# A graph layer on one core: the recurrent cell's slot in another order, its relations as one pass of three bands, and the experts' weights in reading order

## The diff under test

In the cell, the second half's `hidden_new` comes before its `reset_gate` on TensorE, and the relations' product leaves `messages` and follows the third step of edges. The counts are laid in three bands of 32 partitions (high, low, high), the relation vectors too (high, high, low), and one f32r matmul over 96 partitions stands for the four-byte one; the low band of the counts is a new operation of VectorE, the second high band one of ScalarE. On VectorE `add_mix` moves to the slot's start, `add_gru` ahead of the first `blend`, and the second `candidate` and `blend` to either side of the third step. The constants `iota`, `base` and `shift` move into two tiles of `keep["red"]` that hold no sums. In the experts the weights are loaded and split in the order in which TensorE reads them, `order`, and the constants of the router and the biases are prepared behind the first of them.

```diff
@@ -1199,7 +1204,9 @@
                 edges(0, 0)
                 for s, weights in ((0, a["w_ihT"]), (1, a["w_hhT"])):
                     sp.dma_start(raw[s], weights.rearrange(feats, p=P)).then_inc(w_in[s], 16)
-                sp.dma_start(rel[:, :], a["rel"]).then_inc(c_in, 16)
+                sp.wait_ge(set_up, 2)
+                for band in range(0, STACK, BAND):
+                    sp.dma_start(rel[band:band + RELS, :], a["rel"]).then_inc(c_in, 16)
                 sp.dma_start(xT[0][:, :, :], d["xnT"][0]).then_inc(xT_in[0], 16)
                 sp.dma_start(col[:, :], a["gru_cols"]).then_inc(c_in, 16)
                 sp.dma_start(gate_b[:, :], a["gru_gate_cols"]).then_inc(c_in, 16)
...
@@ -1292,9 +1299,10 @@
                 def counts(n, sums):
 
                     pe.wait_ge(copied, n + 1)
+                    pe.wait_ge(counts_low, n + 1)
                     wait(pe, sum_done, sums)
                     for j in range(TPG):
-                        ins = pe.transpose(p_relT[:, j * P:(j + 1) * P], relc[:, j, :],
+                        ins = pe.transpose(p_relT[:, j * P:(j + 1) * P], relc[:, j, :].bitcast(F32),
                                            keep["ident"][:, :])
                     ins.then_inc(relT_mm, 1)
...
@@ -1306,9 +1314,14 @@
                             pe.matmul(p_red[:, b, j * P:(j + 1) * P], red[:, j, b * P:(b + 1) * P],
                                       keep["ident"][:, :], start=(j == 0), stop=False,
                                       skip_group_check=True)
+
+                def relations(n, after=False):
+
                     for b in range(KT):
-                        ins = pe.matmul(p_red[:, b, :], rel[:, b * P:(b + 1) * P], relT[:, :],
+                        ins = pe.matmul(p_red[:, b, :], rel3[:, b * P:(b + 1) * P], relT[:, :],
                                         start=False, stop=True, skip_group_check=True)
+                        if after and b == 0:
+                            ins.then_inc(super_done, 1)
                     ins.then_inc(red_mm, 1)
 
                 def products(to, n, u, b, sides, col0, done, after=False):
...
@@ -1357,8 +1370,9 @@
                     ins.then_inc(out_mm, 1)
 
                 counts(0, 0)
-                pe.wait_ge(c_in, 64)
+                pe.wait_ge(rel_split, 2)
                 messages(0)
+                relations(0)
                 pe.wait_ge(w_split, 2)
 
...
@@ -1372,7 +1386,8 @@
                         turn_back(g - 1, g + 1, after=present(g, 0))
                     if present(g, 1):
                         segment(super_c(i, u, 1))
-                    reset_gate(g, u, 1, after=present(g, 1))
+                    hidden_new(g, u, 1, after=present(g, 1))
+                    reset_gate(g, u, 1)
                     input_new(g, u, 1)
                     if not final(g):
                         counts(g + 1, g)
@@ -1381,7 +1396,8 @@
                         messages(g + 1)
                     if present(g, 2):
                         segment(super_c(i, u, 2))
-                    hidden_new(g, u, 1, after=present(g, 2))
+                    if not final(g):
+                        relations(g + 1, after=present(g, 2))
                     if present(g, 3):
                         segment(super_c(i, u, 3))
...
@@ -1408,8 +1425,9 @@
                     wait(act, red_mm, n)
                     act.activation(red[:, :, :], keep["red"][:, bass.ds(g * TPG, TPG), 0:D], ACT.Copy,
                                    scale=1.0 / PAIR)
-                    act.activation(relc[:, :, :], keep["red"][:, bass.ds(g * TPG, TPG), D:RW],
-                                   ACT.Copy).then_inc(copied, 1)
+                    counted = keep["red"][:, bass.ds(g * TPG, TPG), D:RW]
+                    act.activation(relc[:, :, 0:RELS], counted, ACT.Copy)
+                    act.activation(relc[:, :, 2 * BAND:2 * BAND + RELS], counted, ACT.Copy).then_inc(copied, 1)
 
                 def turned_counts(n):
...
@@ -1445,7 +1463,10 @@
                     act.activation(gn[:, :], gn[:, :], ACT.Tanh, bias=col[:, 2 * KT + b:2 * KT + b + 1]
                                    ).then_inc(tan, 1)
 
+                act.wait_ge(set_up, 2)
                 take(0, 0)
+                act.wait_ge(c_in, 96)
+                act.activation(rel3[:, :], rel[:, :], ACT.Copy).then_inc(rel_split, 1)
                 turned_counts(0)
                 for s in range(2):
...
@@ -1469,10 +1490,10 @@
                     reset_value(g, 1)
                     if not final(g):
                         turned_counts(g + 1)
+                    new_value(g, 1)
                     update_value(g, 1)
                     if not final(g):
                         high_r(g + 1)
-                    new_value(g, 1)
 
                 each_slot(act, slot)
                 act.wait_ge(redo_steps, REDO_STEPS)
...
@@ -1527,8 +1550,6 @@
                     visits = dve.snap(count, min_val=1, max_val=RT)
                     dve.wait_ge(edge_in[u], 16 * (i + 1))
                     wait(dve, super_done, c.n - (RING - 1))
-                    if q == 2:
-                        dve.wait_ge(copied, g + 2)
                     e = edge[u][:, q, :, :]
                     dve.tensor_tensor(msg[c.ring][:, :, 2 * D:MW],
                                       e[:, 2, :].unsqueeze(2).broadcast_to([P, SC, RELS]),
...
@@ -1549,6 +1570,11 @@
                     dve.wait_ge(added, dve.snap(visit) + 1)
                     dve.sem_inc(added_to, 1)
                     load_reach(c.n + 1)
+
+                def low_counts(n, g):
+                    dve.wait_ge(copied, n + 1)
+                    dve.tensor_tensor(relc[:, :, BAND:BAND + RELS], keep["red"][:, bass.ds(g * TPG, TPG), D:RW],
+                                      relc[:, :, 0:RELS].bitcast(F32), ALU.subtract).then_inc(counts_low, 1)
 
                 def first_late():
 
...
@@ -1577,7 +1603,11 @@
 
                 first_late()
                 load_reach(0)
-                dve.wait_ge(c_in, 64)
+                dve.wait_ge(rel_split, 1)
+                dve.tensor_tensor(rel3[2 * BAND:STACK, :], rel[2 * BAND:STACK, :],
+                                  rel3[2 * BAND:STACK, :].bitcast(F32), ALU.subtract).then_inc(rel_split, 1)
+                low_counts(0, 0)
+                dve.wait_ge(c_in, 96)
                 dve.tensor_tensor(gate_b[:, :], gate_b[:, :], col[:, 0:2 * KT], ALU.add
                                   ).then_inc(bias_sum, 1)
...
@@ -1637,36 +1667,43 @@
 
                 low_x(0, 0)
                 low_r(0)
-                dve.wait_ge(copied, 1)
 
                 def slot(g, u, i):
+                    if not zeroth(g):
+                        dve.wait_ge(mid_in, 32 * g)
+                        add_mix(g - 1)
                     candidate(g, 0)
                     segment(g, u, i, 0)
                     segment(g, u, i, 1)
+                    if not zeroth(g):
+                        add_gru(g - 1)
                     blend(g, u, 0)
-                    if not zeroth(g):
-                        dve.wait_ge(mid_in, 32 * g)
-                        add_mix(g - 1)
-                        add_gru(g - 1)
                     if not final(g):
                         low_x(g + 1, 1 - u)
+                        low_counts(g + 1, g + 1)
+                    candidate(g, 1)
                     segment(g, u, i, 2)
+                    blend(g, u, 1)
                     segment(g, u, i, 3)
                     if not final(g):
                         low_r(g + 1)
-                    candidate(g, 1)
-                    blend(g, u, 1)
 
                 each_slot(dve, slot)
                 add_last(dve.snap(visit), flushed)
                 dve.wait_ge(mid_in, 32 * (LAST + 1))
                 add_mix(LAST)
                 add_gru(LAST)
+                first = dve.value_load(redo[0:1, 0:1], min_val=0, max_val=GROUPS - 1)
+                at = dve.alloc_register("dve_redo")
+                dve.reg_mov(at, first)
                 redo_count = dve.value_load(redo[0:1, 1:2], min_val=1, max_val=GROUPS)
                 with dve.Fori(0, redo_count) as r:
...
@@ -1729,27 +1766,38 @@
         softmax_lo, zeroed = m.sem("softmax_lo"), m.sem("zeroed")
         SOFTMAX = 8
         ACC = 1 + NE
+        order = [(l, step - l) for step in range(NE + LAYERS - 1) for l in range(LAYERS)
+                 if 0 <= step - l < NE]
+        place = {le: n for n, le in enumerate(order)}
         n_w = LAYERS * NE
-        EARLY = 2
+        FIRST = 6
 
         with nc.Block() as block:
             @block.sync
             def _(sp):
                 sp.dma_start(x3[0][:, :, :], rows(d["all"], 0)).then_inc(x_in[0], 16)
+
+                def load_weights(n):
+                    l, e = order[n]
+                    sp.dma_start(raw[n % 4][:, :, :], a["w_experts"][l, e]).then_inc(raw_in[n % 4], 16)
+
+                load_weights(0)
```

(140 more changed lines are left out.)

## What the kernel has to compute

```python
xn = _layernorm(x)                                  # x: (12500, 256) f32
# the cell (_L0_gnn_ref), 200000 edges, sorted by dst
msg = xn[src] + relvectors[edge_type_16]            # 16 relations
red = segment_sum(msg, dst, num_segments=12500)
gi, gh = red @ w_ih.T + b_ih, xn @ w_hh.T + b_hh    # three parts each: r, z, n
r, z = sigmoid(i_r + h_r), sigmoid(i_z + h_z)
n = tanh(i_n + r * h_n)
gru = (1 - z) * n + z * xn
x = x + gru + _L0_mix_ref(xn)                       # linear attention and a feed-forward net
# the experts (_L0_ffn_ref), on f = _layernorm(x), eight experts of three 256x256 layers
w = softmax(f @ Wr + br)
h = relu(bn1(f @ W1[e] + b1[e])); h = relu(bn2(h @ W2[e] + b2[e]))
out = x + sum_e w[:, e] * (h @ Wo[e] + bo[e])
```

## Baseline

| | before |
|---|---|
| time, median of 3 runs | 4588.48 us (4580.8 to 4596.12) |
| profiled execution: time, span | 4593.59 us, 4591.8 us |
| busy in the span: PE, DVE, ACT, POOL | 4103.5, 2702.8, 1962.3, 1634.7 us |
| PE busy in 2100:2200, 2200:2300, 2300:2400 (cell) | 87.10, 84.35, 85.04 us |
| PE busy in 2700:2750, 2750:2800, 2800:2850, 2850:2900 (end of the cell, start of the experts) | 28.52, 19.63, 36.68, 44.65 us |
| PE busy in 3000:4590 (experts) | 1566.16 us |

### One profiled run, no edit

The page is one execution under the profiler, slowest core; times in us unless marked ns, Lnnn a source line. Parts: engine busy times, 40 slices in busy tenths (PEclk is TensorE's granted clock), DMA queues, the critical chain, the costliest instruction groups (busy, mean ns, idle before and its releaser), DMA issues. The chain is left out here.

```text
span 4591.8 us, 76230 instructions
## 1 busy us (share of the span) xinstructions
PE 4103.5 (89%) x21992; PEld 3200.5 (70%) x21993; DVE 2702.8 (59%) x6307; ACT 1962.3 (43%) x3094; POOL 1634.7 (36%) x1570
## 2 busy tenths in 40 slices
PE   0798899999999999788888876999999999999999
PEld 0455566666766666566666655888888888888888
DVE  8555456556556566455655545566565665656565
ACT  5443222222222222222222224666666666666666
POOL 2555577777777777445444400000000000000000
PEclk9999899999999999899999987999999999999999
DMA  7665344444444443344433322000000000000000
GB/s 246 205 195 183 104 131 134 127 132 127 128 129 124 124 132 113 108 129 124 127 120 119 115 74 70 19 10 19 10 19 19 10 19 10 19 19 10 19 10 17
DMA packets 249668, 407.95 MB, mean 89 GB/s; under 512 B 42424, under 2 KB 185056, under 8 KB 249440
## 3 DMA queue, kind: packets, MB, share of 16 engines
q0 software_dynamic: 75072, 205.10, 15.2%
q1 hardware_dynamic: 171520, 195.75, 13.1%
q10 hardware_dynamic: 2848, 4.19, 0.3%
HBM read 326.00 MB, written 78.91 MB: 88 GB/s over the span
## 5 line engine op out<-in xcount | busy, mean ns | idle before, releaser
L564 POOL DMA_INDIRECT mix_msg<-xn_pairs,mix_edge_b x1000 | 1030.2, 1030 | 353.5 <-issue 325.7
L2052 DVE TENSOR_TENSOR moe_act_lo<-moe_act,moe_act_hi 128x512 fp32r<-128x512 f32 (+1 forms) x800 | 540.1, 682 | 558.7 <-ACT moe_act_hi L1930 556.2
L1930 ACT ACTIVATE moe_act<-moe_ps_h,moe_shift,moe_scale 128x512 f32<-128x512 f32 (+1 forms) x800 | 619.3, 774 | 433.6 <-PE moe_ps_h L1772 376.8
L1930 ACT ACTIVATE moe_act_hi<-moe_ps_h,moe_shift,moe_scale 128x512 fp32r<-128x512 f32 (+1 forms) x800 | 611.6, 765 | 0.0
L1257 POOL DMA_INDIRECT gru_msg<-xn_pairs,gru_edge x364 | 381.3, 1048 | 420.3 <-PE gru_ps_gate L1323 155.9
L1772 PE MATMUL moe_ps_y<-moe_w_hi,moe_act_hi 128*128 128x256 f32 x1568 | 440.5, 281 | 5.4 <-DVE moe_x L2058 2.6
L1772 PE MATMUL moe_ps_y<-moe_w_lo,moe_act_hi 128*128 128x256 f32 x1568 | 437.9, 279 | 0.0
L1772 PE MATMUL moe_ps_y<-moe_w_hi,moe_act_lo 128*128 128x256 f32 x1568 | 437.4, 279 | 0.0
L598 PE MATMUL mix_ps_seg<-mix_msg,mix_hot 128*128 128x272 f16 x1428 | 344.3, 282 | 66.6 <-DVE mix_hot L945 47.8
L2065 DVE SCALAR_TENSOR_TENSOR moe_x<-moe_ps_y,moe_gate,moe_x 128x256 f32<-128x256 f32 x784 | 325.3, 476 | 130.4 <-PE moe_ps_y L1772 130.4
L1772 PE MATMUL moe_ps_h<-moe_f_hi,moe_w_hi 128*128 128x512 f32 (+1 forms) x800 | 325.1, 406 | 39.4 <-DVE moe_w_lo L1994 21.0
(11 more groups left out here) (236 smaller groups left out, 7822.9 us busy)
## 6 DMA issues: line engine op xcount, KB each, us to landing
mix_msg<-xn_pairs,mix_edge_b POOLq DMA_INDIRECT x1000
xn_turned<-mix_xT SPq DMA_DIRECT2D x26, 512.0 KB, 3.7
mix_xT<-xn_turned SPq DMA_DIRECT2D x26, 512.0 KB
mix_xn<-xn_rows SPq DMA_DIRECT2D x25, 512.0 KB, 4.3
gru_xT<-xn_turned SPq DMA_DIRECT2D x25, 512.0 KB, 3.5
gru_raw<-in_x SPq DMA_DIRECT2D x25, 512.0 KB, 3.8
gru_raw<-mid_rows SPq DMA_DIRECT2D x25, 512.0 KB, 4.9
all_rows<-gru_raw SPq DMA_DIRECT2D x25, 512.0 KB, 3.0
```

Source lines behind the costliest of these rows:

```text
L564: pool.indirect_dma_start(msg[c.ring][:, k, 0:2 * D], None, d["pairs"], bass.IndirectOffsetOnAxis(edge[c.u][:, c.q, 0, k:k + 1], 0)).then_ ...
L1930: ins = act.activation(t[:, b, 0:tiles * P], p_h[l][b][:, 0:tiles * P], ACT.Relu, scale=scale[:, l, c:c + 1], bias=shift[:, l, c:c + 1])
L2052: dve.tensor_tensor(act_lo[l][e % 2][:, b, 0:tiles * P], act_f[l][:, b, 0:tiles * P], act_hi[l][e % 2][:, b, 0:tiles * P].bitcast(F32), AL ...
```

## Timing with the edit

Change in run time: -3.5%.

The changed kernel takes 4426.34 us (median of 4, 4421.7 to 4434.55) beside 4589.13 us for the kernel before in the same rounds; the ratio is 0.9648, with a 95% interval from 0.9626 to 0.967. The difference is 163 us.

What follows compares the result with a forecast made beforehand. TensorE was taken to set the pace in the cell's slots, busy 84 to 87 us of every 100. Slot waits, relations, band set-up and experts summed as 4588 - 82 - 28 + 4 - 20 = 4462 us, range 4425 to 4505.

Steps and rivals of the forecast that it cites:

- The two waits of TensorE in every slot: Cell's slots: waits at hidden_new(g, 0) and the counts' transposes, 4.2 us a slot, shrink to nearly nothing; -82 us over 24 slots.
- The wait for one-hot tiles: Cell's slots: TensorE's wait, 17.8 us before, may grow with VectorE less ahead, so 3.4 us a slot is kept.
- The relations: TensorE's product in the cell: two f32r records replace four four-byte ones, -1.2 us a group, about -28 us.
- The small subtraction on VectorE: Cell, VectorE's added item for the bands: claimed to be off the path.
- The set-up of the bands: Longer set-up of the relations' bands: perhaps +4 us.
- The experts: Start of the experts: TensorE waits 23.4 us for router's and biases' preparation, 21.0 us for weights; 20 us taken as gained.

## Afterwards

### Why the prediction was right, and where it was not

It forecast 4462 us with a range from 4425 to 4505; the measured 4426.34 us lies 1.3 us inside the range's lower end. The direction and the main mechanism held, two terms were the wrong size, and one was missing. The numbers below that are said to be of 21 slots are read from the traces, in the same 21 slots in the middle of the cell.

**The main cause is the new order of the cell's slot.** With the old order put back in the changed kernel, and all else kept, it took 4577.47 us in place of 4426.34. With the relations and, in another kernel, the experts put back instead, the times were 4432.23 and 4459.94 us. These three losses, 151, 6 and 34 us, add up to more than the 163 us of the change, because the first and the second hang together: the bands of the relations brought 11.5 us in 21 slots of the new order and cost 14.4 us in those of the old.

- **The two waits of TensorE in every slot.** The prediction said that the wait at the slot's start (VectorE's second `candidate` stood late in its list) and the wait for the counts (`add_gru` stood behind `blend`) would shrink to nearly nothing. They were 49.0 and 40.7 us in 21 slots, and no such wait is left in those slots.
- **The wait for one-hot tiles.** It was to grow and leave 3.4 us a slot of the gain. It grew from 17.8 to 41.4 us in 21 slots, 1.1 us a slot; TensorE's idle time fell by 3.0 us a slot. Its longest pieces have a cause less general than "VectorE has less ahead": `blend(g, 1)`, 2.1 us, stood between the third and the fourth step of edges. Moved behind the fourth, the longest wait fell from 3.5 to 1.7 us, the total to 32.6 us, and the kernel took 4402.6 us. What holds the rest above the 17.8 us stays open.
- **The granted clock: the term that was missing.** The prediction counted a wait at its own length. But in the kernel before, behind half of the two kinds of waits, products of 512 columns started 0.43 us apart for some three microseconds and then 0.23 us apart: TensorE ran at 1.2 GHz and then at 2.4. With the waits kept and filled by products nobody reads, the mean clock of the 21 slots rose from 0.94 to 1.00, they shrank by 33.3 us, and the kernel before went from 4593.0 to 4555.6 us. The Trainium skill, page "TensorE: Matmul & The Clock Gate", section "HAM oscillation — how this bites in real kernels", describes a loop in which TensorE waits in every pass and so every pass begins at the lower level. The trace here agrees in part: the mean clock is 0.90 to 0.95 in 20 of 21 slots, but only 21 of the 42 waits were followed by the lower level. The same page of the Trainium skill, under "Part 1: The HAM clock gate", gives 426.7 and 215.7 ns from start to start at 512 columns. This trace agrees at the lower level with 0.43 us and shows a little more at the upper, 0.23 us.
- **The relations.** The prediction took their shorter product, 1.2 us a group, wholly as gain: -28 us. The busy time did fall by 28.1 us in 21 slots (580.6 us with the four-byte relations in the new order, 552.5 with the bands). Only 11.5 us of that arrived in the slots: the wait for the one-hot tile was 27.0 us with the long product and 41.4 us with the short one, so that TensorE was early where VectorE was late. Over the whole kernel 6 us remain, within the times' scatter. The small subtraction on VectorE was called off the path; that holds in the new order alone. In the old one it took the wait for the counts from 40.7 to 67.9 us.
- **The set-up of the bands.** It was put at +4 us. From VectorE's first instruction of the cell to the first transposes that turn a group back, three traces with the bands in the new order have 57.4, 59.6 and 60.1 us, and the one with the four-byte relations 54.6 us. So the bands cost some 3 to 5 us there, as forecast.
- **The experts.** Of 44 us of waits at their start the prediction took 20 as gained. 33.6 us were lost when the old phase was put back. The first transposes waited 23.4 us for the biases and router and now 15.0 us for the normed rows; the wait for weights went from 21.0 to 2.0 us. That is 27.4 us. The rest fits the lower clock behind those waits: in the 80 us from these transposes on its mean was 0.84 before and 0.95 after. No run separated it.

That the total lies inside the range owes something to luck. The clock's some 33 us and 14 us of the experts' were not in the forecast, while some 15 of the relations' 28 us did not come; without that shortfall the time would have been below the range.

Order and clock belong together: of the 113.1 us between the 21 slots of before (723.1) and those of the new order with the old relations (610.0), 80.0 us are idle time and 33.1 us busy time.

### What to carry to other kernels

When TensorE waits briefly in every pass of a loop, look in the timeline at the spacing of the matmuls behind several of these waits: where it is doubled, removing the wait is worth more than its length, here 1.6 us a slot on top of 4.3. Price a shorter item on the pacing engine by the wait that comes after it: what another engine releases late takes the gain back, as it did with more than half of the relations'. And where an item is moved into a gap of a second engine's list, ask what stands right behind it.

### What the runs showed of the hardware that was not expected

- The kernel before gained 37 us from 18 additional matmuls in a slot. Work that nobody reads was faster than idling, as it kept the granted clock at 1.00 in the 21 slots, where it had been 0.94.
- Waits of 2.89, 2.03 and 3.37 us are each followed by products at the lower level, and with the relations alone as before so are all eight waits of 1.8 to 1.9 us in 21 slots. But five of 2.8 to 2.9 us in the kernel before and two of 3.4 us in the changed one are not. So the length of a wait alone does not decide it. With VectorE's second `blend` behind the fourth step of edges the longest wait in the 21 slots is 1.7 us, and the mean clock is 1.00 in all of them.
- The product over 96 partitions in f32r is recorded at 434 ns a matmul, with two for a group; the four-byte one over 16 partitions at 613 ns, with four. The product over fewer partitions was no shorter; the format is what else differs between the two.
